# GpSimd's gathers spread over the steps, masks and y table ahead of them; the next x ahead of silu in steps 0 and 1; the norms' chain ahead of the last sums

**Profiler page.** How to read it: one execution, slowest core, us unless ns; L and a number is a source line. 1 busy time by engine, 2 the same in 40 slices (tenths; PEclk the granted TensorE clock), 3 DMA queues, 4 the chain that set the end, 5 groups by cost and what they waited for, 6 DMA issues and landing times.

```text
span 414.1 us, 6018 instructions
## 1 busy us (share of the span) xinstructions
PE 381.1 (92%) x1902; PEld 183.1 (44%) x1902; DVE 217.0 (52%) x465; ACT 187.5 (45%) x294; POOL 160.0 (39%) x199
## 2 busy tenths in 40 slices
PE   2878498999999979999999999999999999999990
PEld 2434254555555534444444444444444444444440
DVE  5865756788876667878625222225222225222234
ACT  4776736788796644688432222222222222222220
POOL 2688985789789961320104500003500003500003
PEclk9989799999999999999999999999999999999996
DMA  7699872235346433094000100000100000200002
GB/s 259 170 370 139 202 110 86 66 79 113 91 103 104 110 78 68 9 220 104 0 2 25 76 2 0 2 0 27 76 0 0 0 0 25 78 0 2 0 0 101
DMA packets 40075, 29.99 MB, mean 72 GB/s; under 512 B 31192, under 2 KB 31216, under 8 KB 40048
## 3 DMA queue, kind: packets, MB, share of 16 engines
q1 hardware_dynamic: 37488, 21.26, 22.1%
q0 software_dynamic: 2560, 8.39, 6.5%
HBM read 18.11 MB, written 4.19 MB: 54 GB/s over the span
## 4 chain that ended last, share of the span: by engine, by line
PE 71%; POOL 13%; DVE 7%; DMA 3%; issue 3%; SPq 1%; ACT 1%; DVEq 0%; POOLq 0%; ACTq 0%
PE bank L1392 39%; PE bank L1400 20%; PE bank L1297 5%; PE bank L1316 5%; POOL xs L502 3%; POOL W L582 2%; POOL w_sum L579 2%; PE bank L1245 2%; POOL W L569 2%; DMA M<-W 2%; POOL ln_tab L510 1%; SPq L438 1%; POOL x2rows L595 1%; DMA xs<-in_x,order 1%; DVE row_hot L905 1%
## 5 line engine op out<-in xcount | busy, mean ns | idle before, releaser
L1392 PE MATMUL bank<-X,W 128*128 128x512 f16 (+1 forms) x768 | 173.3, 379 | 0.0
L1392 PEld LDWEIGHTS bank<-X,W 128*128 128x128 bf16 x768 | 74.9, 98 | 91.0 <-ACT late_norms L794 0.5
L1171 DVE SCALAR_TENSOR_TENSOR cs<-bank,up_mul,cs 128x512 f32<-128x512 f32 x48 | 36.0, 751 | 108.8 <-PE bank L1392 104.7
L1400 PE MATMUL bank<-W,cs 128*128 128x512 bf16 x376 | 88.7, 379 | 0.0
L768 ACT ACTIVATE cs<-bank,gate_mul 128x512 f32<-128x512 f32 x48 | 32.9, 686 | 78.9 <-PE bank L1392 78.8
L775 ACT ACTIVATE cs<-cs 128x512 f16<-128x512 f32 x47 | 29.5, 629 | 79.7 <-DVE cs L1171 79.5
L627 POOL TENSOR_TENSOR xs<-xs,X 128x512 f32<-128x512 f32 x12 | 15.3, 1273 | 125.2 <-DVE X L1223 124.9
L1316 PE MATMUL bank<-M,X 128*128 (+1 forms) x228 | 54.0, 389 | 7.2 <-DVE X L991 5.5
L1400 PEld LDWEIGHTS bank<-W,cs 128*128 128x128 f16 x376 | 36.5, 98 | 43.7 <-DVE cs L1179 0.2
L1297 PE MATMUL bank<-M,hTh 128*128 (+1 forms) x152 | 46.7, 390 | 8.3 <-DVE xs L1020 8.3
L1179 DVE TENSOR_TENSOR cs<-cs 128x512 f16<-128x512 f32 x47 | 33.8, 718 | 31.5 <-ACT cs L775 31.5
(11 more groups left out here) (160 smaller groups left out, 372.6 us busy)
## 6 DMA issues: line engine op xcount, KB each, us to landing
ws<-in_L_ffn_gate_w SPq DMA_DIRECT2D x12, 256.0 KB, 2.7
ws<-in_L_ffn_up_w SPq DMA_DIRECT2D x12, 256.0 KB, 2.7
ws<-in_L_ffn_down_w SPq DMA_DIRECT2D x12, 256.0 KB, 2.8
cs<-in_ctx SPq DMA_DIRECT2D x2, 1024.0 KB, 6.8
X<-in_ctx SPq DMA_DIRECT2D x2, 1024.0 KB, 6.6
xs<-in_x,order POOLq DMA_INDIRECT x16, 7.1
dsc<-in_L_ffn_down_scale SPq DMA_DIRECT2D x1, 256.0 KB, 6.9
X<-x2rows SPq DMA_TRANSPOSE x16, 3.0
```

The source lines that it names most:

```text
L1171: v.scalar_tensor_tensor(out=fuse[:, c % 2, :], in0=UP[c % 2][:], scalar=up_mul[:, c:c + 1], in1=sg[:, c % 2, :], op0=ALU.mult, op1=ALU.mu ...
L1392: ins = t_.matmul(dst[c % 2][:].rearrange("p (t i) -> p t i", t=TPG), w, x2_group(g, part, k), start=(k == 0 and part == 0), stop=(k == KC ...
L1400: ins = t_.matmul(ACC[t][:], fuse_part(g, c, part)[:, t * P:(t + 1) * P], W8[:, down_slab(c), :], start=(c == 0 and part == 0), stop=(c == ...
```

**Starting point.**

| | before |
|---|---|
| median of 3 runs | 417.49 us (417.03 to 418.89) |
| profiled execution, its own time | 415.88 us |
| its span in the trace | 414.1 us |
| granted TensorE clock over the span | 0.979 |
| busy: PE / DVE / ACT / POOL | 381.1 / 217.0 / 187.5 / 160.0 us |
| chain that ended last | PE 71%, POOL 13%, DVE 7%, DMA 3%, issue 3% |

**Reference program.**

```python
def _layernorm(x, axis=-1, eps=1e-05):
    m = jnp.mean(x, axis=axis, keepdims=True); v = jnp.var(x, axis=axis, keepdims=True)
    return (x - m) / jnp.sqrt(v + eps)

# xattn(h, ids, W, W, W): tid = clip(ids, 0, 24999); expert = min(tid // 6250, 3)
for e in range(4):
    g = silu(einsum('bsd,fd->bsf', h, Wg[e])); u = einsum('bsd,fd->bsf', h, Wu[e])
    y = einsum('bsf,df->bsd', g * u, Wd[e])
    out = where((expert == e)[..., None], y, out)

# ffn(x): q(x, w, s) = einsum(x, w.astype(float8_e4m3fn).astype(x.dtype)) * s
    return q(silu(q(x, gate_w, gate_scale)) * q(x, up_w, up_scale), down_w, down_scale)

x = x + tanh(g_xattn[0]) * xattn(layernorm(x), ids, ctx, ctx, ctx)    # x: (4, 512, 512)
x = x + tanh(g_ffn[0]) * ffn(layernorm(x), ...)                       # inner width 1536
```

**Modification.** On GpSimd tiles 10 to 15 are no longer gathered in one piece ahead of the mask: 10 and 11 come behind it, 12 to 15 in pairs at the end of steps 2 and 3, on a semaphore of their own; `y_table` goes from step 1 to step 0, ahead of `expert_low(2)`; `ffn_norm(0)` goes from behind the steps to step 17. On ScalarE `x_high` of the next tile goes ahead of silu in steps 0 and 1, and `slab_abs` from the head of each step to behind the normalising and the high half of h. On VectorE `x1_low` of the next tile goes ahead of `product_h` in steps 0 and 1, the first sum ahead of step 2's slab, the last sum of the loop ahead of step 18's statistics, and `ffn_norms` into step 18. TensorE gets six matmuls in step 0 and four in step 1 into bank 7, which nobody reads.

```diff
--- before.py
+++ after.py
@@ -214,7 +214,7 @@
         tile_tok_done = sem("tile_tok_done")
         order_mm = sem("order_mm")
         order_done = sem("order_done")
-        gathered = [sem(f"gathered{i}") for i in range(6)]
+        gathered = [sem(f"gathered{i}") for i in range(7)]
         mask_done = sem("mask_done")
         walk_done = sem("walk_done")
         scales_done = sem("scales_done")
@@ -518,14 +518,14 @@
             ln_scalars(0, 0, 0, 1)
             gather(3, gathered[2])
             ln_scalars(1, 1, 0, 1)
-            for t in range(4, 7):
+            for t in range(4, 6):
                 gather(t, gathered[3])
             ln_scalars(2, 2, 0, 1)
-            for t in range(7, 10):
+            gather(6, gathered[3])
+            gather(7, gathered[4])
+            ln_scalars(3, 3, 0, 1)
+            for t in range(8, 10):
                 gather(t, gathered[4])
-            ln_scalars(3, 3, 0, 1)
-            for t in range(10, TILES):
-                gather(t, gathered[5])
 
             starts = [base[:, e * TILES:e * TILES + 1] for e in range(1, E)]
 
@@ -570,6 +570,8 @@
                                     ALU.subtract).then_inc(mlow_pool, 1)
 
             step_mask()
+            for t in range(10, 12):
+                gather(t, gathered[5])
 
             def round_slab(n, slot):
 
@@ -600,7 +602,7 @@
                     x2_low(s - X2_LAG)
                 ln_scalars(s + STATS1_LEAD, lo % 2, 0 if lo + STATS1_LEAD < TILES else 1,
                            2 if lo >= STATS2_LAG else 1)
-                if lo == 1:
+                if lo == 0:
                     y_table()
                 if lo < 2:
                     expert_low(lo + 2)
@@ -609,10 +611,14 @@
                     if n == 12:
                         pool.wait_ge(m_ready, E)
                     round_slab(n, slot_of(n, lo, i))
+                if lo in (2, 3):
+                    for t in range(8 + 2 * lo, 10 + 2 * lo):
+                        gather(t, gathered[6])
+                if lo == STEPS - 2:
+                    ffn_norm(0, 0, 2 * KC)
 
             for s in range(STEPS):
                 step(s, s)
-            ffn_norm(0, 0, 2 * KC)
             x2_low(TILES - 5)
             for i in range(3):
                 ln_scalars(STEPS + STATS1_LEAD + i, (STEPS + i) % 2, 1, 2)
@@ -738,10 +744,10 @@
                 a.activation(hTh[:, lo % 2, :], HT[:], ACT.Copy).then_inc(hhi_done, 1)
 
             def step(s, lo):
-                for n in slabs_of(s, lo):
-                    slab_abs(n, slab_slot(n), slab_turn(n), slab_before(n))
+                if lo < 2:
+                    x_high(s + 1)
                 silu(s, lo)
-                if lo < TILES - 1:
+                if 2 <= lo < TILES - 1:
                     x_high(s + 1)
                 if lo + 2 < TILES:
                     normalise(s + 2)
@@ -751,6 +757,8 @@
                     expert_rows_high(lo + 1)
                 if lo == 0:
                     squares(3)
+                for n in slabs_of(s, lo):
+                    slab_abs(n, slab_slot(n), slab_turn(n), slab_before(n))
                 for n in squared_of(s, lo):
                     slab_square(n, n % 2, n)
                 if lo >= NORM2_LAG:
@@ -1058,7 +1066,9 @@
                 if lo == 3:
                     dve.wait_ge(gathered[4], 48)
                 if lo == 6:
-                    dve.wait_ge(gathered[5], 96)
+                    dve.wait_ge(gathered[5], 32)
+                if lo == 8:
+                    dve.wait_ge(gathered[6], 64)
                 first, last = (0 if lo + STATS1_LEAD < TILES else 1), (2 if lo >= STATS2_LAG else 1)
                 slot = lo % 2
                 if first == 0:
@@ -1099,11 +1109,17 @@
             words = walk_words(dve)
 
             def step(s, lo):
+                if lo < 2:
+                    x1_low(s + 1)
                 product_h(s, lo)
-                if lo < TILES - 1:
+                if lo == STEPS - 1:
+                    ffn_norms(SMALL, 0, 2)
+                if 2 <= lo < TILES - 1:
                     x1_low(s + 1)
                 if lo >= 1:
                     h_low(s - 1, lo - 1)
+                if lo == STEPS - 1:
+                    add_expert(s - 2)
                 if lo == 0:
                     dve.wait_ge(gathered[2], 16)
                     tile_stats(3, 0, 3).then_inc(stats_done, 1)
@@ -1124,9 +1140,11 @@
                     expert_low(1)
                     for i in range(WORDS):
                         load_word(v, words, i)
+                if lo == 2:
+                    add_expert(0)
                 for n in slabs_of(s, lo):
                     slab_big(n, slab_slot(n))
-                if lo >= 2:
+                if 3 <= lo < STEPS - 1:
                     add_expert(s - 2)
                 if lo == 4:
                     dve.wait_ge(scales_done, 1)
@@ -1180,7 +1198,6 @@
                                 ALU.subtract).then_inc(fl_done, 1)
 
             h_low(STEPS - 1, STEPS - 1)
-            ffn_norms(SMALL, 0, 2)
             ffn_scales(0, 0, 2)
             late_sum(EARLY)
             late_round(EARLY)
@@ -1339,6 +1356,9 @@
                 if lo == 0:
                     for i in range(WORDS):
                         load_word(t_, words, i)
+                    for i in range(6):
+                        t_.matmul(bank[7][:], row_hot[:, 0, :], row_hot[:, 0:KC, :].rearrange("p c i -> p (c i)"),
+                                  start=True, stop=True)
                 if lo >= 1:
                     turn_h(s - 1, lo - 1)
                 if lo == 1:
@@ -1351,6 +1371,9 @@
                     pe.wait_ge(ssq_done, E)
                     t_.matmul(SMALL[:, M_SUM + E - 1:M_SUM + E], ones32[:], part_ssq[:, E - 1:E], start=True,
                               stop=True).then_inc(msum_done, 1)
+                    for i in range(4):
+                        t_.matmul(bank[7][:], row_hot[:, 0, :], row_hot[:, 0:KC, :].rearrange("p c i -> p (c i)"),
+                                  start=True, stop=True)
                 for n in squared_of(s - 1, lo - 1) if lo >= 1 else ():
                     norms(n, n, n % 2, SMALL, KC * n)
                 if lo < STEPS - 1:
```

**Predicted.** TensorE, busy 92% of the span and without a break from about 156 us, was taken as the bound; 5 + 2 + 1.6 + 2.2 + 0.9 - 0.7 = 11 us, about 1 given back, so 417.5 - 10 = 407.5 us, range 404 to 412.5.

**After the run.** Change in run time: -2.5%.

The changed kernel takes 406.84 us (median of 4 runs, 406.11 to 408.26) beside 417.26 us for the kernel before on the same chips (4 runs): a ratio of 0.975, 95% interval 0.9706 to 0.9794. It is faster by about 10.4 us; 10 were forecast. The profiled executions span 404.4 and 414.1 us, 9.7 apart.

What follows compares the result with a forecast made beforehand.

Steps and rivals of the forecast that it cites:

- The wait for the first sum: Second y product at 48.19 us waits 4.69 us for the first sum; with an earlier y table near 43, about 5 us.
- 2 more for the clock: The second y product ran at the lower clock; over twelve matmuls 2 us more gained, if TensorE idles less.
- Next x ahead of silu in steps 0 and 1: ScalarE and VectorE prepare the next tile's x earlier in steps 0 and 1: some 0.9 us gained.
- the ten matmuls into a bank that nobody reads: Added on TensorE, 2 to 3 us of work lying mostly in idle time: 0.7 us charged.
- The Abs in front of silu: At 63.66 us silu stood behind an Abs waiting for a slab; with Abs last in the step, TensorE regains 1.6 us.
- The norms' chain: At 156.04 us TensorE waits 2.24 us for a sum behind this chain; begun a step earlier, 2.2 us gained.
- GpSimd's later work: GpSimd paces 124 to 146 us and now carries four gathers into steps 2 and 3: about 1 us given back.

**Why the prediction was right, and which terms were off.**

**Main cause.** The 10.4 us come mainly from two orders that need each other. GpSimd wrote the y table at 47 us, behind all sixteen gathers (about 1.25 us apart) and four subtractions of 4.50 us together, and the layer norm's scalars of tile 4 at 39.8 us, behind the gathers; the first sum into `xs`, and TensorE's second y product behind it, waited for both, one after the other. Now four gathers and the subtractions come later, the scalars are made at 36.6 us and the table is written at 38.5, and z of step 4 starts at 45.79 instead of 52.83. With GpSimd's old order put back in the changed kernel the time was 412.74 us, 5.9 more (0.9911 of the kernel before instead of 0.975). But with GpSimd's new order alone only 4.2 us were gained (412.37 against 416.54): TensorE came earlier to step 5, where silu stood behind an Abs that waited 5.14 us for a weight slab, and z of step 7 was only 3.8 us earlier. With the Abs behind the high half of h the changed kernel keeps the gain; put back at the head of the step it cost 5.6 us (412.42, or 0.9886 of the kernel before). Moved alone, in the kernel before, the Abs was worth nothing (ratio 1.0002, 0.9987 to 1.0018).

A third part is smaller and acts at the end of the steps: with the FFN weights' norms (a chain of small operations on VectorE and GpSimd) computed behind the steps again, the time was 409.78 us, 2.9 more (0.9846 of the kernel before). These differences compare runs of different sessions, in which the kernel before took 417.26, 416.54 and 415.87 us; by the ratios the three parts cost 6.7, 5.7 and 4.0 us when undone, each uncertain by about 2. The two main orders together, without the rest of the change, were not run.

**The wait for the first sum (forecast: second y near 43 us, worth 5, and 2 more for the clock).** Right in place and size: the y starts at 42.97 us, and it runs from 42.97 to 45.7 where it ran from 48.2 to 53.0. z of step 4 is 7.0 us earlier. The reasoning that VectorE's own statistics would end the wait after the table also held: the table is ready 3.3 us before the sum starts. Its count was off: thirteen gathers ahead of the table, then nine, where the timelines have sixteen and twelve; the difference of four is the same. And it named only the table as what the sum waits for, though it moved tile 4's scalars in its estimate as well, and the table was the smaller part: the sum starts 5.2 us earlier, and 3.2 of that are tile 4's scalars, which reach it through ScalarE's normalised x and high half of h (VectorE's low half of h starts at 38.85 instead of 42.03); 1.6 are the wait for the table itself, and 0.4 a slab's maximum that stood ahead of the sum. This split is read from the two timelines; scalars and table were not moved one at a time. The place of that maximum was not priced by the prediction, and it counts for more in the new order: with GpSimd's part alone the sum stood behind that slab's maximum, which took 1.44 us, and started at 43.10, 1.0 us later than the 42.08 of the changed kernel.

**Next x ahead of silu in steps 0 and 1, and the ten matmuls into a bank that nobody reads (forecast: 0.9 gained, 0.7 charged).** By the traces both should have been zero. z of step 1 ran at 2.76 us instead of 4.45 and z of step 2 started 2.2 us earlier, but everything up to the second y ends in the same wait for the first sum, whose time other engines set. Left out, the ten matmuls made z of step 1 slow again, and the second y still started at 42.94; the time was 406.34 us, the same. The step that failed is adding a gain ahead of a wait to the gain of the wait itself. The earlier x was not tried alone. But with GpSimd's part alone, where x keeps its old place, the high half of h that the sum's turn on VectorE hangs on started at 37.90 us, against 38.24 in the changed kernel: no gain of its own reaches the first sum.

**The Abs in front of silu (forecast: 1.6, simply added).** The difference between z of step 5 and z of step 6 gave 1.75 us in the trace, so the sum came out, which was luck. As a statement of what the Abs's place is worth it failed: 5.6 us when it alone is undone, zero when it alone is done. SyncE issues the slab's load once the last expert's transposes have landed, so it hangs on GpSimd's subtractions and on DMA, not on TensorE: the Abs found its slab at 58.2 to 62.7 us in the five kernels with GpSimd's new order, and at 63.7 in the kernel before. The earlier TensorE is, the longer silu stands behind it: silu ran 2.6 us after its z was done in the kernel before, 3.4 us with GpSimd's new order alone, and 5.9 us in the changed kernel with the Abs back at the head of the step, where the slab also came 1.7 us later than in the changed kernel. The wait of 1.58 us in the old trace priced it only for the old timing. The Trainium skill, "PSUM — Partial Sum Buffer", section "Engine vs sequencer instructions", says that ScalarE, VectorE and GpSimd queues are strict FIFO; the traces agree: in that last kernel silu, with its z ready since about 54.8 us, ran at 60.70, right behind the Abs at 60.16.

**The norms' chain (forecast: 2.2).** The wait of 2.24 us ahead of the last y went, and the y of step 18 gained 2.4 us on the y of step 17. A cost beside it was missed: the chain went in front of the low half of h on VectorE, one of its small multiplications took 1.23 us instead of 0.17, and TensorE waited 1.66 us there. The y of step 17 gave back 0.85 us that way (8.20 us behind z of step 18 instead of 7.35). Undone alone, the chain's move cost 3.4 us of span, as the returned idle of 2.32 us was followed by a y 1.7 us longer. So the term was too high for the profiled pair, a net 1.5 us, and too low for the removal in the changed kernel, where the slower clock came on top.

**GpSimd's later work (forecast: 1 given back).** From z of step 7 to z of step 18 the kernel before took 67.3 us (72.95 to 140.25) and the changed one 67.6 (64.48 to 132.06): 0.3, not 1. The rounding is not what gave time back; the order on VectorE was.

The sum by the trace: 7.04 by z of step 4, 0.33 lost by z of step 5, 1.75 at step 6, 0.27 and 0.85 lost up to the y of step 17, 2.40 at the last y, 9.74 in all. That the forecast of 10 came so near was partly luck. The 0.9 of the earlier x stood against the 0.7 charged for the matmuls, neither of which the traces bear out. And 0.65 too much for the norms' chain, with 0.33 lost unforeseen at step 5, stood against 0.73 too much given back for GpSimd.

**What to carry to other kernels.**

Follow a wait back through the in-order queues: an engine that is 39% busy set the pace here, as two short results that TensorE needed stood behind work nobody needed yet. Price a moved wait in the timing that the rest of the change makes, not in the old trace: removing one wait can lengthen the next, so two changes were worth 4.2 and 0 us alone, and yet cost 5.9 and 5.6 us when either was undone. And do not add what is gained ahead of a wait to what is gained by shortening it.

**What the runs showed of the hardware.**

An idle stretch of a little over 2 us was often followed by TensorE at 1.2 GHz: behind 2.43, 2.12, 2.36 and 2.32 us of idle time twelve matmuls took 4.45, 4.45, 4.30 and 4.4 us instead of 2.75. It was not certain: in the profiled execution of before, the last y ran at full speed behind 2.24 us, in the kernel with only the Abs moved slowly behind 2.25 (155.1 to 159.4). The second y of the changed kernel ran at full speed behind 2.47 us (granted clock 1.00 from 42.9 to 45.8), and z of step 2, again with only the Abs moved, slowly behind 1.65 (4.45 us). So the length of the last idle stretch does not settle it, and such a stretch can cost 1.7 us more than itself. The stretch of 24.9 to 29.4 us of before, in the view by stretches (stretch, length, busy time and count of PE, PEld, DVE, ACT and POOL, PEclk, DMA share, GB/s):

```profile
24.90:29.40 4.50, 4.49 (x14) 1.95 (x15) 2.88 (x5) 3.76 (x4) 3.77 (x5) 0.62 1.05 401
```

The mean granted clock of it is 0.62, most of it at 1.2 of 2.4 GHz. The Trainium skill, "TensorE: Matmul & The Clock Gate", section "Part 1: The HAM clock gate (the "warmup" mystery)", gives the same two levels and says that the gate follows how busy TensorE has been. The traces agree: twelve matmuls took 4.45 us in the stretch shown, at a granted clock of 0.62, and 2.75 us at full clock, and each slow stretch named here came behind idle time.

In the changed kernel VectorE's multiplication of 128x8 elements took 1.23 us while GpSimd's subtraction of 128x512 ran, and both ended at 138.4 us; in the kernel before the same instruction took 0.17 us. Another small one of VectorE, `f_scale`, took 1.12 us in the kernel before, beside a GpSimd subtraction of 1.16 us that ended with it, and 0.26 us in the changed one. The Trainium skill, "SBUF — State Buffer", section "SBUF: two separate sides", says that a VectorE instruction with two SBUF inputs and a GpSimd one that reads SBUF take turns on a shared port for whole instructions; the multiplication's row agrees, and no run here separated it from other reasons.

The load of slab 4 was issued at different times in the changed kernel and the one without the ten matmuls, at 54.94 us in the one and 59.29 in the other, though their orders on GpSimd and SyncE are the same. SyncE waits there for the last expert's transposes to land, 1.9 us in the one and 5.6 us in the other. Why they landed up to 4 us later stays open.
